# Eigenvectors of a 256-node graph on one core: sign vote, hop rescale and sweep ends rearranged over four engines

**Profile.** How to read it: one execution, slowest core, us unless ns; L and a number is a source line. 1 busy time by engine, 2 the same in 40 slices (tenths; PEclk the granted TensorE clock), 3 DMA queues, 4 the chain that set the end, 5 groups by cost and what they waited for, 6 DMA issues and landing times.

```text
span 1694.9 us, 25301 instructions
## 1 busy us (share of the span) xinstructions
PE 1286.1 (76%) x5951; PEld 1065.1 (63%) x5954; DVE 1289.3 (76%) x6256; ACT 607.0 (36%) x2109; POOL 400.7 (24%) x2101
## 2 busy tenths in 40 slices
PE   6999999999976667774463434606978899999998
PEld 5777888888855555553342322505657588989897
DVE  7898988888788888888989999984752245555555
ACT  1222222222233443221212222401223377868675
POOL 4333333334445555553101100000000001000000
PEclk9999999999999999999776765757989999999999
DMA  6000000000000000000000000000000000000001
GB/s 162 1 1 1 1 1 1 2 1 1 1 1 1 1 2 1 1 1 1 0 1 0 1 0 1 1 0 1 1 0 1 0 1 1 1 1 26 1 26 50
DMA packets 23401, 12.63 MB, mean 7 GB/s; under 512 B 5075, under 2 KB 22230, under 8 KB 23254
## 3 DMA queue, kind: packets, MB, share of 16 engines
q1 hardware_dynamic: 23254, 11.03, 2.5%
HBM read 6.83 MB, written 4.19 MB: 7 GB/s over the span
## 4 chain that ended last, share of the span: by engine, by line
DVE 48%; PE 32%; issue 9%; POOL 6%; ACT 4%; DVEq 1%; DMA 0%; POOLq 0%
PE bank L800 10%; PE bank L802 6%; DVE A L928 4%; DVE RC L1020 4%; DVE O L1028 3%; PE bank L575 3%; DVE pa L1016 3%; PE bank L578 3%; DVE O L910 3%; DVE O L1024 2%; DVE junk L880 2%; DVE zc L922 2%; DVE wk L914 2%; PE bank L718 2%; PE bank L745 2%
## 5 line engine op out<-in xcount | busy, mean ns | idle before, releaser
L522 ACT ACTIVATE H<-bank,gate_b 128x128 f32<-128x128 f32 (+2 forms) x624 | 213.5, 438 | 81.9 <-PE bank L802 79.3
L578 PEld LDWEIGHTS bank<-O 128*128 128x128 f32 x764 | 201.3, 344 | 0.0
L800 PE MATMUL bank<-O,WlT 128*128 128x128 f32 (+1 forms) x896 | 191.8, 328 | 7.7 <-DVE O L1311 5.6
L587 PE MATMUL bank<-O,y 128*128 128x2 f32 x510 | 142.4, 349 | 65.7 <-DVE y L880 60.3
L575 PE MATMUL bank<-ident,O 128*128 128x128 f32 x382 | 148.2, 457 | 48.1 <-DVE O L910 35.4
L409 ACT ACTIVATE ncp<-pc,RC 128x2 f32<-128x2 f32 (+1 forms) x254 | 74.9, 295 | 291.9 <-DVE RC L901 291.9
L587 PEld LDWEIGHTS bank<-O,y 128*128 128x128 f32 x510 | 128.4, 312 | 77.8 <-issue 72.6
L802 PE MATMUL bank<-H,WlT 128*128 128x128 f32 (+2 forms) x768 | 169.1, 301 | 0.0
L800 PEld LDWEIGHTS bank<-O,WlT 128*128 128x128 f32 x896 | 148.0, 192 | 24.6 <-issue 7.3
L578 PE MATMUL bank<-O 128*128 128x1 f32 x764 | 162.7, 305 | 0.0
L595 PE MATMUL bank<-ident,pc 128*128 128x128 f32 x381 | 147.8, 457 | 5.3 <-DVE pc L899 2.2
(11 more groups left out here) (378 smaller groups left out, 3079.0 us busy)
## 6 DMA issues: line engine op xcount, KB each, us to landing
X<-in_x SPq DMA_DIRECT2D x2, 2048.0 KB, 13.2
out<-X SPq DMA_DIRECT2D x32, 128.0 KB, 1.9
adj_sb<-in_adj SPq DMA_DIRECT2D x1, 256.0 KB, 3.1
W1s<-in_L_gnn_W SPq DMA_DIRECT2D x1, 64.0 KB, 11.1
W2s<-in_L_gnn_W SPq DMA_DIRECT2D x1, 64.0 KB, 4.1
Wg0s<-in_L_gnn_Wg SPq DMA_DIRECT2D x1, 64.0 KB, 3.9
Wg1s<-in_L_gnn_Wg SPq DMA_DIRECT2D x1, 64.0 KB, 3.8
Wl<-in_L_gnn_Wih SPq DMA_DIRECT2D x1, 0.5 KB, 6.8
```

The costliest lines, as they stand in the source:

```text
L522: ins = a(gates[:, q, i, 0:n], gate_at(p, q, i), fn, bias=gate_b[:, p - 1, i:i + 1])
L578: ins = mm(bank[0][:, 0:1], R[:, b, k, 0:1].to_broadcast([P, P]), R[:, b, k, 0:1], start=(b == bl[0]), stop=(b == 1))
L587: ins = mm(sb_[:, 0:2], y[:, 1:2].to_broadcast([P, P]), R[:, 1, k, :], start=True, stop=(k >= P - 1))
L800: last = mm(gate_at(p, q, i), WlT[:, 0, p - 1, i, :], window(c, p, t, part), start=True, stop=(t == 0))
```

**Old kernel.**

| what | value |
|---|---|
| median of 3 runs | 1697.78 us (1697.2 to 1698.26) |
| the profiled execution's own time | 1696.75 us |
| its span in the trace | 1694.9 us |
| busy: PE / DVE / ACT / POOL | 1286.1 / 1289.3 / 607.0 / 400.7 us |
| chain that ended last | DVE 48%, PE 32%, issue 9%, POOL 6%, ACT 4% |
| 887 to 1073 us (second and third sweep): DVE, PE busy | 184.93 and 68.69 of 186 us |
| 1103 to 1141 us (hops to norm): DVE, PE busy, granted PE clock | 35.67 and 0.00 of 38 us, 0.50 |
| 1141 to 1157 us (norm to sign): DVE, PE busy, granted PE clock | 12.14 and 2.07 of 16 us, 0.50 |
| 1165 to 1185 us (spectral layer begins): PE busy, granted PE clock | 20.00 of 20 us, 1.00 |

**Reference program.**

```python
deg = jnp.sum(A, axis=0) + jnp.sum(A, axis=1) - jnp.diagonal(A)
L_norm = d_inv_sqrt[:, None] * (jnp.diag(deg) - A) * d_inv_sqrt[None, :]
_, U = jnp.linalg.eigh(L_norm)
agg = jnp.einsum('mn,bnd->bmd', U.T, features)
h = jax.nn.relu(agg @ W1 + b1)
x = x + jnp.einsum('nm,bmd->bnd', U, h @ W2 + b2)
# then: layer norm, two graph convolutions with adj, LSTM windows of length 1 to 4, residual
```

**Patch.**

- The sweep ends use one operation for all lanes in place of one for each of four lanes; the comparisons are fused with the sums; the interval matmuls take bf16 operands; the sign changes of the last half are taken before the correction; the memsets that start a sweep go to GpSimd.
- Identities that GpSimd added to matrices of the orthogonal transform are now added by TensorE in PSUM, with further matmuls.
- `nn4` and `nbs` are computed by ScalarE during the second sweep, the starting values of the segments by GpSimd.
- The hop rescale every four hops becomes one every three, taken from an earlier hop and multiplied into a later hop's matrix, interleaved with the hops.
- The join weights and the position weights of the sign are computed on GpSimd while VectorE goes on; the sign is one weighted sum over the 15 joins; `z` is scaled once, by sign over norm.
- The four bias copies from PSUM go from VectorE to ScalarE.

```diff
             g.tensor_copy(R[:, :, 0:K, 1], ident[:, :, 1:N]).then_inc(S["consts"], 1)
+            g.tensor_scalar(tau_row[:], junk2[:].rearrange("p b n -> p (b n)"), 0.5, None, ALU.mult).then_inc(S["consts"], 1)
+            g.tensor_scalar(tau_col[:], tau_col[:], 0.5, None, ALU.mult).then_inc(S["consts"], 1)
+            pool.wait_ge(S["consts"], 24)
+            g.tensor_scalar(fold[:], fold[:], 0.5, None, ALU.mult).then_inc(S["consts"], 1)
+
+            def begin_sweep():
+                for row, rows, val in ((14, 1, 0.0), (15, 1, 1.0), (30, 1, 0.0), (31, 2, 1.0), (33, 1, 0.0)):
+                    ins = g.memset(poly[:, row:row + rows], val)
+                ins.then_inc(S["ring_ready"], 1)
+
+            begin_sweep()
...
-                elif i < 17 and i % 2 == 1:
-                    r = (i - 3) // 2
-                    pool.wait_ge(act, 5 + 3 * r)
-                    g.tensor_tensor(IP[:], ident[:], Pm[:], ALU.add).then_inc(me, 1)
-                elif i == 18:
-                    pool.wait_ge(act, 27)
-                    g.tensor_tensor(Yn[:], Yn[:], ident[:], ALU.add).then_inc(me, 1)
...
+            tt = g.tensor_tensor
+            pool.wait_ge(S["pre_ready"], 1)
+            at = slice(15, 255, 16)
+            inv_ = bnd[:, 7:8].to_broadcast([P, CUTS])
+            tt(fix["e"][:], off[:, at], inv_, ALU.mult).then_inc(S["cut_pre"], 1)
+            g.tensor_scalar(fix["sg"][:], NG[:, at, 0], 0.0, 2.0, ALU.is_le, ALU.mult).then_inc(S["cut_pre"], 1)
+            g.memset(fix["thr"][:], -1.0).then_inc(S["cut_pre"], 1)
+            g.memset(steps[:, :, 0:1], 0.0)
+            g.memset(wh[:, :, 7:8], 8.0).then_inc(S["cut_pre"], 1)
...
+
+            pool.wait_ge(S["lo_ready"], 1)
+            for e in range(2):
+                g.memset(uv[:, :, e, 0], float(e))
+                ins = g.memset(uv[:, :, e, 1], float(1 - e))
+            ins.then_inc(S["uv_ready"], 1)
+
+            pool.wait_ge(S["q_ready"], 1)
+            pool.wait_ge(S["cut_pre"], 7)
+            e2 = fix["e"][:].unsqueeze(1).to_broadcast([P, 2, CUTS])
+            tt(cab[:, 0], q4[:, 0:2, at], e2, ALU.subtract)
+            tt(cab[:, 1], q4[:, 2:4, 15:240:16][:, :, ::-1], e2, ALU.subtract).then_inc(S["cut_ab"], 1)
+            pool.wait_ge(S["cut_rec"], 1)
+            g.tensor_scalar(cab[:], cab[:], BIG, -BIG, ALU.min, ALU.max).then_inc(S["cut_g"], 1)
+            pool.wait_ge(S["cut_g"], 1)
+            tt(cut["g"][:], cab[:, 0], cab[:, 1], ALU.add).then_inc(S["cut_g"], 1)
...
+            tt(cut["g"][:], cut["g"][:], fix["er"][:].unsqueeze(1).to_broadcast([P, 2, CUTS]), ALU.mult).then_inc(S["cut_g"], 1)
+
+            pool.wait_ge(S["pick_ready"], 1)
+            g.tensor_scalar(steps[:, :, 1:CUTS + 2], junk2[:, :, 15:256:16], 1.0, None, ALU.min).then_inc(S["cut_wh"], 1)
...
+            tt(wh[:, :, 3:15:8], steps[:, :, 8:17:8], steps[:, :, 0:9:8], ALU.subtract).then_inc(S["cut_wh"], 1)
...
+            g.tensor_scalar(wh[:, :, 3:15:8], wh[:, :, 3:15:8], 4.0, None, ALU.mult).then_inc(S["cut_wh"], 1)
...
+                    if n == 20:
+                        act.wait_ge(S["pre_ready"], 1)
+                        act.wait_ge(S["wlt_ps"], 8)
+                        a(nn4[:, 0:2], ne2[:, 0:N].unsqueeze(1).to_broadcast([P, 2, N]), ACT.Copy, scale=bnd[:, 4:5])
+                        a(nn4[:, 2:4], ne2[:, N:0:-1].unsqueeze(1).to_broadcast([P, 2, N]), ACT.Copy, scale=bnd[:, 4:5])
+                        a(nbs[:], NG[:, :, 0], ACT.Copy, scale=bnd[:, 6:7]).then_inc(S["pre_ready"], 1)
...
+            act.wait_ge(S["bgm_ps"], 1)
+            a(b2bc[:], bank[6][:, 0:D], ACT.Copy)
+            a(rowsum_T[:], bank[6][0:1, N:2 * N], ACT.Copy).then_inc(S["biases"], 1)
+            act.wait_ge(S["bgm_ps"], 2)
+            a(bg0m[:], bank[5][:, 0:N].rearrange("p (b d) -> p b d", b=NB), ACT.Copy)
+            a(bg1m[:], bank[5][:, N:2 * N], ACT.Copy).then_inc(S["biases"], 1)
             act.wait_ge(S["z_norm"], 1)
-            a(zn[:], ssq[:], ACT.Sqrt).then_inc(S["z_root"], 1)
+            a(zn[:], ssq[:], ACT.Sqrt, scale=0.25).then_inc(S["z_root"], 1)
...
-            def mm256(dst, L, R):
+            def mm256(dst, L, R, plus=()):
                 for m in range(NB):
                     for b in range(NB):
-                        last = mm(bank[dst][:, m * N:(m + 1) * N], L[:, b, m * P:(m + 1) * P], R[:, b, :], start=(b == 0), stop=(b == 1))
+                        last = mm(bank[dst][:, m * N:(m + 1) * N], L[:, b, m * P:(m + 1) * P], R[:, b, :], start=(b == 0), stop=(b == 1 and not plus))
+                    for i, M in enumerate(plus):
+                        last = mm(bank[dst][:, m * N:(m + 1) * N], idf, M[:, m, :], start=False, stop=(i + 1 == len(plus)))
...
-                        pe.wait_ge(pool, 5 + r)
-                        mm256(3, IP, RT).then_inc(me, 1)
+                        if r == 0:
+                            pe.wait_ge(pool, 4)
+                        mm256(3, Pm, RT, plus=(RT,)).then_inc(me, 1)
...
-                    mm256(2, MT, Rm).then_inc(me, 1)
+                    mm256(2, MT, Rm, plus=(ident, ident)).then_inc(me, 1)
...
+                    by_lane = lam[:, 0:w].rearrange("p (q i) -> p q i", q=LANES)
+                    link(stt(out=by_lane, in0=fine[:, 0:f].unsqueeze(1).to_broadcast([P, LANES, f]), scalar=step,
+                             in1=lo[:].unsqueeze(2).to_broadcast([P, LANES, f]), op0=ALU.mult, op1=ALU.add))
...
+                changes(2 * (s + 1) * NCH - 1, w)
                 tt(pb2[:, 0, 0:w], x_ab[:, 0], x_ab[:, 1], ALU.mult)
                 link(tt(pb2[:, 1, 0:w], x_ab[:, 0], poly[:, 31, 0:w], ALU.mult))
                 dve.wait_ge(S["ends_in"], s + 1)
+                ts(pb2[:, 0, 0:w], pb2[:, 0, 0:w], 0.0, None, ALU.is_gt)
                 link(tt(pb2[:, 1, 0:w], pb2[:, 1, 0:w], ends[:, 1, 0:w], ALU.mult))
-                ts(pb2[:, 0, 0:w], pb2[:, 0, 0:w], 0.0, 2.0, ALU.is_gt, ALU.mult)
-                link(ts(pb2[:, 1, 0:w], pb2[:, 1, 0:w], 0.0, 2.0, ALU.is_gt, ALU.mult))
-                tt(corr[:, 0:w], pb2[:, 1, 0:w], pb2[:, 0, 0:w], ALU.subtract).then_inc(S["corr_ready"], 1)
-                changes(2 * (s + 1) * NCH - 1, w)
-                if s + 1 < SWEEPS:
-                    begin(WIDTH[s + 1])
+                stt(out=corr[:, 0:w], in0=pb2[:, 1, 0:w], scalar=0.0, in1=pb2[:, 0, 0:w], op0=ALU.is_gt, op1=ALU.subtract).then_inc(S["corr_ready"], 1)
                 dve.wait_ge(S["down_cp"], s + 1)
+                dve.wait_ge(S["ends_ps"], 2 * s + 2)
...
                 link(stt(out=m4, in0=m0, scalar=e2mid[:], in1=m1, op0=ALU.mult, op1=ALU.add))
-                link(tt(m0, m4, m2, ALU.mult))
-                link(ts(m1, m0, 0.0, 2.0, ALU.is_gt, ALU.mult))
-                link(ts(m2, m3, 0.0, 2.0, ALU.is_gt, ALU.mult))
-                link(tt(m3, m1, m2, ALU.subtract))
+                tt(m0, m4, m2, ALU.mult)
+                total = shift_sum[:, 0:w]
                 dve.wait_ge(S["sweep_ps"], 2 * (s + 1) * NCH)
-                v.tensor_reduce(shift_sum[:, 0:w], bank[0][:].rearrange("p (g i) -> p i g", i=w), AX.X, ALU.add).then_inc(S["sweep_used"], 1)
+                v.tensor_reduce(total, bank[0][:].rearrange("p (g i) -> p i g", i=w), AX.X, ALU.add).then_inc(S["sweep_used"], 1)
                 dve.wait_ge(S["sweep_used"], s + 1)
-                link(tt(shift_sum[:, 0:w], shift_sum[:, 0:w], m3, ALU.add))
+                link(stt(out=total, in0=m3, scalar=0.0, in1=total, op0=ALU.is_gt, op1=ALU.subtract, reverse1=True))
+                link(stt(out=total, in0=m0, scalar=0.0, in1=total, op0=ALU.is_gt, op1=ALU.add))
...
-                    link(v.memset(shift_sum[:, w:w + 1], 1.0))
-                    tau = tau_row[:].rearrange("p q a r -> p (q a r)")
-                    link(ts(ind1, tau, shift_sum[:, w - 1:w], None, ALU.is_gt))
-                    link(ts(ind0, tau, shift_sum[:, 0:1], None, ALU.is_gt))
+                    link(ts(ind1, tau_row[:], shift_sum[:, w - 1:w], None, ALU.is_gt))
+                    ts(ind0, tau_row[:], shift_sum[:, 0:1], None, ALU.is_gt)
+                    v.tensor_copy(sums_b[:, 0:w], total)
+                    link(v.memset(sums_b[:, w:w + 1], 1.0))
                     tt(ind0, ind0, ind1, ALU.subtract).then_inc(S["loc_in"], 1)
                     dve.wait_ge(S["loc_ps"], 1)
-                    for j in range(LANES):
-                        link(ts(junk3[:, j], bank[7][:, j * P:j * P + w], tau_col[:, j:j + 1], None, ALU.is_lt, ALU.add, accum_out=cnt[:, j:j + 1]))
-                        link(tt(cnt[:, j:j + 1], cnt[:, j:j + 1], bank[7][:, j * P + w:j * P + w + 1], ALU.mult))
-                        link(stt(out=cnt[:, j:j + 1], in0=bank[7][:, j * P + w + 1:j * P + w + 2], scalar=float(w), in1=cnt[:, j:j + 1], op0=ALU.mult, op1=ALU.add))
+                    found = bank[7][:].rearrange("p (q i) -> p q i", q=LANES)
```

(178 more changed lines are left out.)

74 lines of the change are left out of this document (29 added, 45 removed).

**Predicted.** VectorE was taken to bound the region, through its sweep recurrence and then the eigenvector stage, where TensorE idles. Savings of 7 + 6 + 6 + 12 + 1.5, about 33 us, gave 1665 us, between 1656 and 1676.

**Effect.** The kernel now needs 2.2% less time.

The changed kernel takes 1660.62 us (median of 4 runs, 1659.4 to 1660.92), where the kernel before takes 1697.49 us beside it: a ratio of 0.9781, 95% interval 0.9764 to 0.9798. 36.9 us are gone; 32.5 were forecast, and the time lies inside the range of 1656 to 1676 us.

What follows compares the result with a forecast made beforehand.

Steps and rivals of the forecast that it cites:

- a loss of 2 us: In the recurrences: new ring memsets on GpSimd may return 2 us of the about 8 us gained there.
- The first sweep end: End of first sweep: matmul wait 3.67 to 1 us, lane steps 4.55 to about 2.2, two fused operations; about 7 us.
- The two other ends and the set-up: Later sweep ends: same lane steps, set-up moved to ScalarE and GpSimd; 6 us for both together.
- GpSimd's additions: Sweep recurrences: nine identity additions that slow VectorE leave GpSimd; about 8 us come back, 6 after the memsets.
- The sign: Eigenvector stage, bias copies to last sign operation: 15.1 us shrink to some 3, saving 12 us.
- The hops: Hop rescale, three groups of five dependent steps of 0.17 us, becomes interleaved: 1.5 us saved.
- The rival: Some forty new GpSimd operations each block VectorE about 0.94 us, returning 38 us: about 1703 us; slower given 0.02.
- TensorE's extra matmuls: Extra identity matmuls lie beside VectorE's recurrence and should cost nothing.

**Why the prediction was right.**

The main cause is that VectorE's serial chain between the tridiagonal reduction and the signed eigenvectors became shorter, with TensorE waiting for its end before and after. From the norm to the signed vectors alone 16.42 us became 3.62. Behind the signed vectors the program does the same work as before. The forecast added up the parts of this chain and came to 32.5 us; 36.9 were measured, 36.0 in the two profiled executions. Most of the 3.5 us between forecast and traces are a loss of 2 us that did not come and 1.2 us more at the hops.

- **The first sweep end, forecast 7 us:** the traces show 7.05. The wait for the interval matmuls fell from 3.67 to 0.47 us (1 us was forecast), the lane steps from 4.55 to 2.19 (2.2 was forecast), and the steps ahead of them lost 1.5 us. For those the forecast's 7 us leave 2 us; it names two fused operations there and no row that gives their size. With the old ends put back alone, the kernel took 1672.51 us and the wait was 3.66 us again. Two things differ in this wait, the operands and TensorE's granted clock: 0.50 (1.2 GHz) beside the fp32 matmuls in both kernels that have them, 1.00 (2.4 GHz) beside the bf16 matmuls in the profiled execution after. The kernel with the old sign block put back has bf16 operands at a granted clock of 0.50; its VectorE row at this place:

```profile
874.30 0.42 DVE L1112 TENSOR_TENSOR RC<-bank,tau_col 128x256 f32<-128x256 f32 x1 [0.58 <-PE bank L691]
```

  At the same clock, then, the wait is 3.66 us with fp32 and 0.58 with bf16: the operands make 3.1 of the 3.2 us, the clock 0.1. The fp32 matmuls leave two records each and start over 3 us (877.03 to 880.08), the bf16 ones over 0.3 (873.78 to 874.08). That the total met the forecast so closely is in part luck: the same new end took 10.2 us in the two runs that change only the sign, and 11.03 in the profiled execution after.
- **The two other ends and the set-up, forecast 6 us:** 2.93 + 3.28 = 6.2 us, but not all from these parts. With the old ends put back alone the two were 1.9 and 1.5 us longer, and about 1.75 us are the set-up. The remaining 1.07 us, in the second end, come back when GpSimd's additions alone return. What was taken off VectorE there is not all gained, either. In the second end it now waits for TensorE's sum of the sign changes, where it had no wait before (VectorE's timeline after):

```profile
983.33 0.69 DVE L1151 TENSOR_REDUCE shift_sum<-bank 128x128 f32<-128x512 f32 x1 [0.82 <-PE bank L735]
```

- **GpSimd's additions, forecast 8 us back and 2 lost to the new memsets:** the recurrences gained 7.16 us, seven stalls of 1.02, and the second end 1.07. With the additions put back on GpSimd alone the kernel took 1668.97 us, 8.35 more, and the stalls were back. The 2 us loss is the term that failed. Beside GpSimd's memsets VectorE's operations keep their length:

```profile
981.19 0.90 POOL L291 MEMSET O<- 128x128 f32 x5 [110.35 <-DVE corr L1135]
...
981.64 0.28 DVE L1145 TENSOR_TENSOR O<-O 128x128 f32<-128x128 f32 x1
```

  (Timeline of the kernel after, second sweep end; GpSimd's row, then VectorE's. The same operation took 0.28 us in the kernel before, with no GpSimd operation beside it.)
- **The sign, forecast 12 us:** 12.8. With the old sign block put back alone the kernel took 1672.05 us, 11.4 more, and the stretch from the norm to the sign 16.41 us in place of 3.62. With only the new weights moved to VectorE it took 1663.70 us: GpSimd hides 3.1 us. In the trace of before, the four bias copies and a wait of 2.17 us for TensorE between them took 3.4 us of this stretch (1141.32 to 1144.76). The rest, about 6 us, is left for the fewer operations of the weights and the vote; it was not put back apart.
- **The hops, forecast 1.5 us:** 2.68, the gain most mis-sized in proportion. The forecast took the old rescale at 15 steps of 0.17 us, 2.55 us, which leaves about 1 us for the new one. The old one cost 3.1 us (9.23 less 15 hops of 0.41), since dependent steps start 0.2 us apart; the 16 operations of the new one cost 0.4. VectorE's timeline after shows the chain with them in it:

```profile
1083.08 0.17 DVE L1213 TENSOR_TENSOR prod<-VT,Pm 128x16 f32<-128x16 f32 x1
1083.17 0.15 DVE L1216 TENSOR_REDUCE lmax<-Pm 128x4 f32<-128x8 f32 x1
1083.29 0.17 DVE L1223 TENSOR_TENSOR Pm<-prod 128x8 f32<-128x8 f32 x1
1083.38 0.16 DVE L1227 TENSOR_SCALAR lmax<-lmax 128x4 f32<-128x4 f32 x1
1083.49 0.18 DVE L1213 TENSOR_TENSOR prod<-VT,Pm 128x16 f32<-128x16 f32 x1
1083.59 0.17 DVE L1220 RECIPROCAL lmax<-lmax 128x4 f32<-128x4 f32 x1
1083.70 0.17 DVE L1223 TENSOR_TENSOR Pm<-prod 128x8 f32<-128x8 f32 x1
1083.79 0.17 DVE L1231 TENSOR_TENSOR VT<-VT,lmax 128x16 f32<-128x16 f32 x1
1084.00 0.17 DVE L1213 TENSOR_TENSOR prod<-VT,Pm 128x16 f32<-128x16 f32 x1
```

  A hop (from one `prod` to the next) takes 0.41 us with a reduction and a clamp between its two dependent operations, as the first hop does without (1082.26 to 1082.67). Only the hop whose last operation waits for the rescaled matrix takes 0.51. Fifteen hops of 0.41 and four times 0.1 are the 6.55 us.
- **The rival, that some forty GpSimd operations each block VectorE for 0.94 us, about 1703 us:** it did not happen. The stretch beside which the weights are computed took 27.73 us, 28.10 before. It is GpSimd that gets longer, as its own timeline after shows:

```profile
1108.85 0.24 POOL L388 TENSOR_SCALAR cab<-cab 128x60 f32<-128x60 f32 x1 [2.58 <-DVE cab L1258]
1109.17 0.69 POOL L390 TENSOR_TENSOR cut_g<-cab 128x30 f32<-128x30 f32 x1
...
1112.62 0.57 POOL L401 TENSOR_TENSOR cut_g<-cut_g,fix_er 128x30 f32<-128x30 f32 x1
...
1115.95 0.64 POOL L411 TENSOR_SCALAR wh<-wh 128x4 f32<-128x4 f32 x1
```

  The operation on 60 elements takes 0.24 us, those on 30 and 4 elements 0.57 to 0.69 beside VectorE's long ones. The whole chain ends at 1116.59 us, before the norm is there (1117.24), so its length costs nothing.
- **TensorE's extra matmuls, forecast to cost nothing:** 18 matmuls by an identity (36 records in the trace) joined the sweeps, and the recurrences lost only the stalls. The wait of 0.82 us in the second end is not theirs: there TensorE had waited 1.20 us for VectorE and ran only the sum, at a granted clock of 0.50 (981.37 to 983.28).

Open in part: the stretch behind the signed `z` is 0.9 us longer in the profiled execution after (538.74 against 537.86 us), and 0.5 to 0.9 longer in the four experiments. 0.4 us of it is there 21 us behind the sign. TensorE restarts at a granted clock of 0.50 in both kernels, but between 6 and 8 us behind the sign the clock averages 0.59 after and 0.80 before. Between the levels 0.50 and 1.00 that is some 0.84 us more at half speed, an estimated 0.42 us lost. With the old sign block put back alone the clock averages 0.69 there, by the same estimate 0.22 us lost, and 0.22 us are seen. In the old sign block TensorE computes the biases shortly before the sign (2.07 us busy between 1141 and 1157 us); after, it has done so by 1085 us and idles until the sign. That this work just ahead of the sign lets the clock rise sooner fits both, but no run tries it alone. The other half of the 0.9 us, which arises from 80 us behind the sign on, stays open.

**What to carry to other kernels.**

Where one engine runs a chain of small dependent operations and the others wait, count its dependent operations, not its busy time, and hang side work into the gaps between them: in the hops it was nearly free there (0.4 us for 16 operations). Work for a helper engine is worth moving when it ends before its consumer, but a large two-input operation on GpSimd took most of its time out of VectorE's operations beside it (about 1.0 of 1.3 us); matmuls by an identity that accumulate in PSUM did the same addition without that.

**What the runs showed of the hardware.**

GpSimd's addition of 128x512 fp32 and VectorE's operations beside it held one another up, and either could be the one that waited. In the trace of before, timeline of both engines in the second sweep:

```profile
911.93 4.52 POOL L336 TENSOR_TENSOR O<-ident,Pm 128x512 f32<-128x512 f32 x1 [37.86 <-ACT Pm L417]
...
915.24 1.36 DVE L1016 SCALAR_TENSOR_TENSOR pa<-lam,dbh,O 128x128 f32<-128x128 f32 x1
```

Here GpSimd's addition takes 4.52 us in place of 1.28, VectorE goes on undisturbed for the first 3.3 us, and the stall of 1.0 us then falls on one of its operations as elsewhere. So the length of a GpSimd operation does not tell what it costs VectorE: the stall was about 1.0 us for 1.3 and for 4.5 us alike, and none was seen for small ones. The Trainium skill, SBUF — State Buffer, section Who interferes with whom, says that a VectorE instruction with two SBUF inputs contends with a GpSimd instruction that reads SBUF, but not with one that only writes it. The traces agree: the stalled recurrence steps read `lam` and `O`, and beside GpSimd's memset (0.90 us) VectorE's two-input operation on `O` kept its 0.28 us. But two inputs are not needed for a stall. In the trace of before, beside the addition at 992.30 us, a VectorE operation with one input took 1.30 us; after, without the addition, it takes 0.23 us:

```profile
992.36 1.30 DVE L1064 TENSOR_SCALAR RC<-RC 128x128 f32<-128x128 f32 x1
```

Two VectorE operations that don't depend on one another start 0.09 to 0.12 us apart, two that do 0.20 to 0.23 (1083.08, 1083.17 and 1083.29, 1083.49 above; 1118.71 and 1118.94 in the sign). The Trainium skill, VectorE: DVE Perf Modes, section The DRAIN you can't avoid, says that chaining operations without semaphores does not skip the wait until the engine's pipeline is empty, but also that a next operation that is not held starts earlier. The rows show the second: for operations of 4 to 30 elements a partition, leaving out the wait about halves the distance, and for those of 128 elements in the segment recurrence it goes from 0.42 to 0.31 us (1063.80 to 1064.22, and 1063.18 to 1063.49).
